# The shared expert's last 48 gate and 48 up columns in one stationary matrix, their product on partitions 64 to 127

## Chip, core and metric

One core of one Trainium2 chip (trn2). The metric is device microseconds of one execution of the whole program. The engines are named as in the profile: PE is TensorE (PEld its weight loads), DVE is VectorE, ACT is ScalarE, POOL is GpSimd, SP is SyncE.

## What is computed

The input is x of 8 x 256 tokens with 128 features. Four layers follow, each with a layer norm before it and a residual sum behind it: a state-space layer, a feed-forward layer, an attention layer with mixed heads, and the same feed-forward layer again. The feed-forward layer is a mixture of 8 experts, of which each token takes 2, plus a shared expert that every token takes; each expert has 176 inner columns:

```python
scores = jax.nn.softmax(xf @ w_router.T, axis=-1)
topk_w, topk_idx = jax.lax.top_k(scores, K)                 # K = 2 of E = 8
topk_w = topk_w / (topk_w.sum(axis=-1, keepdims=True) + 1e-20)
cw = (jax.nn.one_hot(topk_idx, E, dtype=xf.dtype) * topk_w[..., None]).sum(axis=1)
g = jnp.einsum('th,ehi->tei', xf, wg)
u = jnp.einsum('th,ehi->tei', xf, wu)
eo = jnp.einsum('tei,eih->teh', jax.nn.silu(g) * u, wd)
y = jnp.einsum('te,teh->th', cw, eo)
y = y + jax.nn.silu(xf @ wg_s) * (xf @ wu_s) @ wd_s          # the shared expert
```

## The kernel before

The feed-forward layer (feed_forward, run twice: the *first pass* and the *second pass*) takes the 2048 tokens in 4 chunks of 512 (CHUNK). The inner columns of all experts stand side by side and are cut into KT = 13 tiles of 128: tiles 0 and 1 hold the shared expert's 176 columns (SHARED = 2), padded with zeros to 256, and tiles 2 to 12 hold the routed experts' 8 x 176 columns. So tile 1 has 48 columns of weights and 80 of zeros. Chunks and tiles are counted from 0; n = c * KT + k numbers the tiles of a pass.

Every engine has a program of its own, in an order written out by hand, and meets the others at counting semaphores. A tile passes through the engines like this:

- PE, gate (line 1384) and up (line 1394): the tile's gate and up columns times the chunk's 512 tokens, into one of two gate banks (g_bank) and one of three up banks (u_bank) of PSUM. Each product is three matmuls (split3, lines 189 to 191): weights and tokens are kept as a high and a low part, and high by high, high by low, and low by high are summed.
- ACT, gated (line 1105): silu of the gate bank into SG. A gate bank may be written again when its silu is done: gate(n) waits for silu of tile n - 2.
- DVE, product (line 723): for routed tiles first the multiplication of SG by the experts' weights (line 729; SPREAD is a PSUM bank in which PE has transposed these weights), then SG times the up bank into HF (line 733). up(n) waits for the product of tile n - 3.
- ACT, high_part (line 1111): the rounded high part HH of HF (line 1115). POOL, low_part (line 362): the rest HL (line 364).
- PE, down (line 1404): the down-projection of the tile, three matmuls again, summed over the 13 tiles in bank 6. It comes LAG = 3 tiles behind the gate, so beside tile 1 of a chunk stands the down-projection of tile 11 of the chunk before.

PE's order in a chunk is gate(k), up(k), at some k four transposes or the router's matmuls for the next chunk, and down(n - 3). What differs between chunks is the side work: in chunk 0 DVE and POOL still make the layer norm of later chunks (tile_statistics, means; POOL's deviations, lines 317 and 318), ACT switches its table to exp for the routing and back (line 1103), and DVE makes the routing weights; in the last chunk of the first pass the attention layer's start is mixed in.

side_by_side lays the weights out on the host; one DMA each brings the gate, up and down weights in, and they are split into high and low parts once, for both passes.

Of the kernel before, what the change touches and what calls it, by code (L numbers as in the profile page):

```python
# [34 lines left out]
SHARED = math.ceil(FF / P)  # L35
LAG = 3
# [33 lines left out]
def build(nc, x, w_in_out, w_ssm, w_ssm_out, ssm_cols, log_gamma, w_router, w_gate, w_up, w_down,  # L70
          w_qkv, w_pre, w_post, w_attn_out, b_attn_out, rope, ident, expert_no, out):
    with ExitStack() as ctx:
# [194 lines left out]
        def g_bank(n):  # L267
            return bank[n % 2]

        def u_bank(n):  # L270
            return (bank[5], bank[2], bank[3])[n % 3]
# [35 lines left out]
        def _(pool):  # L307
# [40 lines left out]
            def feed_forward(f):  # L348
# [13 lines left out]
                def low_part(n):  # L362
                    pool.wait_ge(G["hi"], n + 1)
                    nc.gpsimd.tensor_tensor(HL[n % 5][:, :], HF[n % 4][:, :], HH[n % 5][:, :].bitcast(F32),  # L364
                                            ALU.subtract).then_inc(G["lo"], 1)

# [67 lines left out]
        def _(dve):  # L434
# [232 lines left out]
            def feed_forward(f, ready, then=None):  # L667
# [55 lines left out]
                def product(c, k):  # L723
                    n = c * KT + k
                    dve.wait_ge(G["silu"], n + 1)
                    if k >= SHARED:
                        if k == SHARED:
                            dve.wait_ge(G["cw"], c + 1)
                        link(nc.vector.tensor_tensor(SG[n % 3][:, :], SG[n % 3][:, :], SPREAD, ALU.mult))  # L729
                    if n >= 4:  # L730
                        dve.wait_ge(G["lo"], n - 3)
                    dve.wait_ge(G["u"], n + 1)
                    nc.vector.tensor_tensor(HF[n % 4][:, :], SG[n % 3][:, :], u_bank(n)[:, :],  # L733
                                            ALU.mult).then_inc(G["h"], 1)
# [156 lines left out]
        def _(act):  # L891
# [198 lines left out]
            def feed_forward(f, then=None):  # L1090
# [14 lines left out]
                def gated(n):  # L1105
# [3 lines left out]
                    nc.scalar.activation(SG[n % 3][:, :], g_bank(n)[:, :], ACT.Silu).then_inc(G["silu"], 1)  # L1109

                def high_part(n):
# [3 lines left out]
                    nc.scalar.copy(HH[n % 5][:, :], HF[n % 4][:, :]).then_inc(G["hi"], 1)  # L1115
# [93 lines left out]
        def _(pe):  # L1209
# [137 lines left out]
            def feed_forward(f, then=None, before=None, between=None):  # L1347
# [36 lines left out]
                def gate(c, k):  # L1384
                    n = c * KT + k
                    ks = slice(k * P, (k + 1) * P)
                    if n >= 2:
                        pe.wait_ge(G["silu"], n - 1)
# [15 lines left out]
                def down(n):  # L1404
# [5 lines left out]
                    split3(k == 0, bank[6][:, :], WDH[:, ks], WDL[:, ks], HH[n % 5][:, :], HL[n % 5][:, :],  # L1410
# [11 lines left out]
                def chunk(c):  # L1422
                    last = c == CHUNKS - 1
                    for k in range(KT):
                        n = c * KT + k
                        gate(c, k)
                        up(c, k)
# [150 lines left out]
def laid_out(L0_attn_a_u, L0_attn_a_W_in, L0_attn_a_W_out, L0_attn_a_Wp, L0_attn_a_bp, L0_attn_a_alpha_log,  # L1578
# [4 lines left out]
    def side_by_side(routed, shared):  # L1583
        per = P // E
        by_tile = np.transpose(routed.reshape(E, P, FF // per, per), (1, 2, 0, 3)).reshape(P, E * FF)
        return np.concatenate([np.pad(shared, ((0, 0), (0, SHARED * P - FF))), by_tile], axis=1)
# [4 lines left out]
    shared_down = np.pad(L0_ffn_wd_s, ((0, SHARED * P - FF), (0, 0)))  # L1591
# [8 lines left out]
        w_gate=side_by_side(L0_ffn_wg, L0_ffn_wg_s),  # L1600
        w_up=side_by_side(L0_ffn_wu, L0_ffn_wu_s),
# [28 lines left out]
```

## Time and profile before

| what | value |
|---|---|
| median of 3 runs | 633.96 us (633.65 to 634.28) |
| the profiled execution | 631.38 us, span 629.1 us |
| mean granted clock of TensorE over the span | 0.972 |
| PE matmuls | 579.1 us busy (92%), 3218 |
| PE weight loads | 496.7 us (79%) |
| DVE, ACT, POOL | 500.8 (80%), 461.0 (73%), 346.9 us (55%) |
| first pass, second pass | from about 85 to 212 us, from about 502 to 626 us |

The span goes from the first to the last instruction; the execution's time has some microseconds around it. A busy share is an average over the whole program, which has stages with different limits, so the stages of the passes are read apart. Matmuls overlap: one is written with 0.39 us, but the next starts 0.23 us after it, and so 'busy' PE only says that it never stood still.

### The profile page before, as it was taken

To read this page: it belongs to the slowest core of one execution; us is meant where nothing else is said; L and a number is where in the kernel's file an instruction comes from. 1 tells how busy PE (TensorE), PEld (TensorE's weight loads), DVE (VectorE), ACT (ScalarE), POOL (GpSimd) and SP (SyncE) were. 2 spreads that over 40 slices of the span, in tenths; PEclk is the share of its full clock that TensorE was granted. 3 is DMA by queue.
4 is the path that set the end of the run, shared out by engine and by line. 5 is a ranking of instruction groups with operands and counts; after the bars stand their busy time and mean duration, and the time that the engine had idled before them with its cause. 6 is when DMAs were issued, how large, how long until landed. Compare 5 with 4: busy or idle time off the path is not lost.

```text
span 629.1 us, 11845 instructions
## 1 busy us (share of the span) xinstructions
PE 579.1 (92%) x3218; PEld 496.7 (79%) x3218; DVE 500.8 (80%) x1223; ACT 461.0 (73%) x1164; POOL 346.9 (55%) x446
## 2 busy tenths in 40 slices
PE   4778389999999889999999999999999789999996
PEld 4654266888887668999999999999999568888884
DVE  4687978677778788999999999999888687685764
ACT  3888445766655358999999999999999457666553
POOL 3000228867575576555665556655654167775754
PEclk9988759999999999999999999999999999999999
DMA  9000010000000000000000000000000000000001
GB/s 285 6 1 0 1 34 0 2 1 1 1 1 1 0 2 0 0 2 0 0 0 0 0 0 0 0 0 1 0 1 1 1 1 1 1 17 2 17 1 33
DMA packets 8366, 6.49 MB, mean 10 GB/s; under 512 B 1296, under 2 KB 7696, under 8 KB 8336
## 3 DMA queue, kind: packets, MB, share of 16 engines
q1 hardware_dynamic: 7776, 5.67, 3.0%
q10 hardware_dynamic: 560, 0.46, 0.2%
q8 instruction: 14, 0.23, 0.2%
q14 instruction: 16, 0.13, 0.1%
HBM read 5.07 MB, written 1.05 MB: 10 GB/s over the span
## 4 chain that ended last, share of the span: by engine, by line
PE 82%; DVE 7%; ACT 5%; POOL 2%; issue 2%; DMA 1%; POOLq 0%; ACTq 0%; DVEq 0%
PE PS L1510 17%; PE PS L189 17%; PE PS L190 16%; PE PS L191 16%; PE PS L1530 9%; PE PS L1226 2%; DVE FW L456 1%; PE PS L1363 1%; POOL HL L364 1%; DVE stats L444 1%; DVE F L556 1%; DMA ID<-ident 1%; POOL rs L318 1%; PE PS L1419 1%; PE PS L1214 1%
## 5 line engine op out<-in xcount | busy, mean ns | idle before, releaser
L364 POOL TENSOR_TENSOR HL<-F,HH 128x512 fp32r<-128x512 f32 x104 | 134.3, 1293 | 63.6 <-ACT HH L1115 63.2
L420 POOL TENSOR_TENSOR F<-F,rz 128x256 f32<-128x256 f32 x128 | 78.7, 615 | 101.6 <-DVE rz L854 101.0
L1510 PE MATMUL PS<-F,FW 128*128 (+1 forms) x512 | 131.3, 380 | 0.1
L1186 ACT ACTIVATE F<-PS,nmax 128x256 f32<-128x256 f32 x256 | 120.5, 483 | 3.0 <-DVE nmax L863 3.0
L858 DVE TENSOR_TENSOR HL<-PS,HH 128x512 fp32r<-128x512 f32 x128 | 88.5, 691 | 23.0 <-ACT HH L1181 20.2
L1109 ACT ACTIVATE F<-PS 128x512 f32<-128x512 f32 x104 | 62.1, 598 | 54.4 <-PE PS L191 52.9
L729 DVE TENSOR_TENSOR F<-F,PS 128x512 f32<-128x512 f32 x88 | 60.1, 683 | 46.4 <-ACT F L1109 33.4
L189 PE MATMUL PS<-HH,VH 128*128 128x256 f32 x256 | 95.8, 374 | 0.2 <-DVE HL L858 0.2
L1510 PEld LDWEIGHTS PS<-F,FW 128*128 128x128 f32 x512 | 87.6, 190 | 7.2 <-issue 0.4
L863 DVE TENSOR_REDUCE nmax<-PS 128x2 f32<-128x512 f32 x128 | 87.1, 680 | 0.1
L1115 ACT CAST HH<-F 128x512 fp32r<-128x512 f32 x104 | 64.1, 616 | 27.4 <-DVE F L733 27.3
L1181 ACT CAST HH<-PS 128x512 fp32r<-128x512 f32 x128 | 75.3, 588 | 11.3 <-PE PS L1530 1.2
L733 DVE TENSOR_TENSOR F<-F,PS 128x512 f32<-128x512 f32 x104 | 71.2, 687 | 13.6 <-PE PS L191 6.5
L414 POOL TENSOR_TENSOR FW<-F,WPRE 128x256 f32 (+1 forms) x128 | 78.3, 613 | 3.4 <-issue 0.7
L1530 PE MATMUL PS<-ID,F 128*128 128x128 f32 x512 | 77.0, 273 | 2.4 <-POOL F L420 1.7
L190 PE MATMUL PS<-HL,VH 128*128 128x256 f32 x256 | 72.1, 282 | 0.0
L191 PE MATMUL PS<-HH,VL 128*128 128x256 f32 x256 | 71.6, 280 | 0.0
L1192 ACT ACTIVATE F<-F,rz 128x256 f32<-128x256 f32 x128 | 66.3, 518 | 0.0
L1530 PEld LDWEIGHTS PS<-ID,F 128*128 128x128 f32 x512 | 59.3, 140 | 3.2 <-POOL F L420 3.2
L869 DVE SCALAR_TENSOR_TENSOR F<-PS,WPOST,F 128x256 f32 (+1 forms) x128 | 61.5, 480 | 0.4 <-PE PS L191 0.4
L1186 ACT ACTIVATION_READ_ACCUMULATOR F<-PS,nmax 128x1 f32 x256 | 54.1, 211 | 0.0
L189 PEld LDWEIGHTS PS<-HH,VH 128*128 128x128 f32 x256 | 48.4, 189 | 4.9 <-DVE HL L858 1.7
(191 smaller groups left out, 1209.0 us busy)
## 6 DMA issues: line engine op xcount, KB each, us to landing
X<-x SPq DMA_DIRECT2D x4, 256.0 KB, 5.3
out<-X SPq DMA_DIRECT2D x4, 256.0 KB, 2.3
FW<-w_gate SPq DMA_DIRECT2D x1, 832.0 KB, 6.5
FW<-w_up SPq DMA_DIRECT2D x1, 832.0 KB, 8.1
FW<-w_down SPq DMA_DIRECT2D x1, 832.0 KB, 10.6
FW<-rope SPq DMA_DIRECT2D x1, 512.0 KB, 3.4
WQ<-w_qkv SPq DMA_DIRECT2D x1, 320.0 KB, 3.7
WS<-w_ssm ACTq DMA_DIRECT2D x1, 256.0 KB, 5.5
```

Of the source, the lines that this page charges most:

```text
L189: nc.tensor.matmul(out_ap, wh, mh, start=start, stop=False)
L190: nc.tensor.matmul(out_ap, wh, ml, start=False, stop=False)
L191: return nc.tensor.matmul(out_ap, wl, mh, start=False, stop=stop)
L364: nc.gpsimd.tensor_tensor(HL[n % 5][:, :], HF[n % 4][:, :], HH[n % 5][:, :].bitcast(F32), ALU.subtract).then_inc(G["lo"], 1)
L414: nc.gpsimd.tensor_tensor(QP[k][:, :], QT[:, bass.ts(x // HEADS, T)], WPRE[:, bass.ds(x % HEADS, 1)].broadcast_to([P, T]), ALU.mult).then_ ...
L420: nc.gpsimd.tensor_tensor(PN[k][:, T:2 * T], PN[k][:, T:2 * T], rz[k][:, 1:2].broadcast_to([P, T]), ALU.mult).then_inc(SH["pn"], 1)
L858: nc.vector.tensor_tensor(PTL[k][:, :], bank[2 + k % 2][:, :], PTH[k][:, :].bitcast(F32), ALU.subtract).then_inc(SH["lo"], 1)
L863: nc.vector.tensor_reduce(nmax[k][:, :], score_bank(k)[:, :].rearrange("p (i j) -> p i j", j=T), AX.X, ALU.max, negate=True).then_inc(SH[" ...
L1181: nc.scalar.copy(PTH[k][:, :], bank[2 + k % 2][:, :]).then_inc(SH["hi"], 1)
L1186: last = nc.scalar.activation(PN[k][:, i * T:(i + 1) * T], score_bank(k)[:, i * T:(i + 1) * T], ACT.Exp, bias=nmax[k][:, i:i + 1], accum_o ...
L1510: last = nc.tensor.matmul(score_bank(k)[:, i * T:(i + 1) * T], QP[k][:, i * P:(i + 1) * P], KF[:, bass.ts(x // HEADS, T)], start=True, sto ...
L1530: last = nc.tensor.transpose(bank[2 + k % 2][:, j * T + i * P:j * T + (i + 1) * P], PN[k][:, i * T + j * P:i * T + (j + 1) * P], ID[:, :])
```

## The change

Tile 1 of the gate weights now holds both halves of the shared expert's rest: 48 gate columns in its columns 0 to 47 and the 48 up columns in 64 to 111, each half padded with zeros to 64. One gate product gives both: gate values on partitions 0 to 63 of the gate bank, up values on partitions 64 to 127. No up-projection is issued for tile 1. ACT's silu reads partitions 0 to 63 and writes SG's partitions 64 to 127; DVE multiplies these by the up values in the same gate bank; ACT, POOL and the down-projection work on partitions 64 to 127 alone, and the down weights of tile 1 stand on rows 64 to 111. The gate bank of tile 1 is free after DVE's product, not after silu, so tile 3's gate waits for that product. DVE's waits for up-projections count one fewer per chunk (ups). On POOL, ahead of tile 1's low part, a memset of the tile idle is issued and waited for (link), and behind it POOL waits for the low part to be done. The up weights are laid out by the same function and keep 13 tiles; their tile 1 is not read.

```diff
--- before.py
+++ after.py
@@ -33,6 +33,8 @@
 E, TOPK, FF = 8, 2, 176
 KT = math.ceil((E + 1) * FF / P)
 SHARED = math.ceil(FF / P)
+SPLIT = P // 2
+BOTH = SHARED - 1
 LAG = 3
 LN_EPS = 1e-5
 EPS_A, EPS = 1e-4, 1e-12
@@ -267,6 +269,13 @@
         def g_bank(n):
             return bank[n % 2]
 
+        def ups(n):
+
+            return n // KT * (KT - 1) + (n % KT + 1 if n % KT < BOTH else n % KT)
+
+        def rows(n):
+            return slice(SPLIT, P) if n % KT == BOTH else slice(0, P)
+
         def u_bank(n):
             return (bank[5], bank[2], bank[3])[n % 3]
 
@@ -361,8 +370,13 @@
 
                 def low_part(n):
                     pool.wait_ge(G["hi"], n + 1)
-                    nc.gpsimd.tensor_tensor(HL[n % 5][:, :], HF[n % 4][:, :], HH[n % 5][:, :].bitcast(F32),
+                    r = rows(n)
+                    if n % KT == BOTH:
+                        link(nc.gpsimd.memset(idle[:, :], 0.0))
+                    nc.gpsimd.tensor_tensor(HL[n % 5][r, :], HF[n % 4][r, :], HH[n % 5][r, :].bitcast(F32),
                                             ALU.subtract).then_inc(G["lo"], 1)
+                    if n % KT == BOTH:
+                        pool.wait_ge(G["lo"], n + 1)
 
                 def chunk(c):
                     for k in range(KT):
@@ -729,9 +743,10 @@
                         link(nc.vector.tensor_tensor(SG[n % 3][:, :], SG[n % 3][:, :], SPREAD, ALU.mult))
                     if n >= 4:
                         dve.wait_ge(G["lo"], n - 3)
-                    dve.wait_ge(G["u"], n + 1)
-                    nc.vector.tensor_tensor(HF[n % 4][:, :], SG[n % 3][:, :], u_bank(n)[:, :],
-                                            ALU.mult).then_inc(G["h"], 1)
+                    if k != BOTH:
+                        dve.wait_ge(G["u"], ups(n))
+                    r, u = rows(n), g_bank(n) if k == BOTH else u_bank(n)
+                    nc.vector.tensor_tensor(HF[n % 4][r, :], SG[n % 3][r, :], u[r, :], ALU.mult).then_inc(G["h"], 1)
 
                 def chunk(c):
 
@@ -1106,13 +1121,15 @@
                     act.wait_ge(G["g"], n + 1)
                     if n >= 3:
                         act.wait_ge(G["h"], n - 2)
-                    nc.scalar.activation(SG[n % 3][:, :], g_bank(n)[:, :], ACT.Silu).then_inc(G["silu"], 1)
+                    r = rows(n)
+                    nc.scalar.activation(SG[n % 3][r, :], g_bank(n)[0:r.stop - r.start, :], ACT.Silu).then_inc(G["silu"], 1)
 
                 def high_part(n):
                     act.wait_ge(G["h"], n + 1)
                     if n >= 5:
                         act.wait_ge(G["dn"], n - 4)
-                    nc.scalar.copy(HH[n % 5][:, :], HF[n % 4][:, :]).then_inc(G["hi"], 1)
+                    r = rows(n)
+                    nc.scalar.copy(HH[n % 5][r, :], HF[n % 4][r, :]).then_inc(G["hi"], 1)
 
                 def result(c):
                     act.wait_ge(G["dn"], (c + 1) * KT)
@@ -1385,7 +1402,7 @@
                     n = c * KT + k
                     ks = slice(k * P, (k + 1) * P)
                     if n >= 2:
-                        pe.wait_ge(G["silu"], n - 1)
+                        pe.wait_ge(G["h" if (n - 2) % KT == BOTH else "silu"], n - 1)
                     else:
                         pe.wait_ge(*free_gate[n])
                     split3(True, g_bank(n)[:, :], WGH[:, ks], WGL[:, ks], XH[:, c * CHUNK:(c + 1) * CHUNK],
@@ -1407,7 +1424,8 @@
                     if k == 0 and c > 0:
                         pe.wait_ge(G["yt"], c)
                     ks = slice(k * P, (k + 1) * P)
-                    split3(k == 0, bank[6][:, :], WDH[:, ks], WDL[:, ks], HH[n % 5][:, :], HL[n % 5][:, :],
+                    r = rows(n)
+                    split3(k == 0, bank[6][:, :], WDH[r, ks], WDL[r, ks], HH[n % 5][r, :], HL[n % 5][r, :],
                            stop=k == KT - 1).then_inc(G["dn"], 1)
 
                 def turn_back(c):
@@ -1424,7 +1442,8 @@
                     for k in range(KT):
                         n = c * KT + k
                         gate(c, k)
-                        up(c, k)
+                        if k != BOTH:
+                            up(c, k)
                         if k == (4 if c == 0 else 2):
                             spread_weights(c)
                         if n >= LAG:
@@ -1580,15 +1599,19 @@
              L0_attn_b_w_out, L0_attn_b_b_out, L0_ffn_w_router, L0_ffn_wg, L0_ffn_wu, L0_ffn_wd, L0_ffn_wg_s,
              L0_ffn_wu_s, L0_ffn_wd_s):
 
-    def side_by_side(routed, shared):
+    whole = BOTH * P
+
+    def side_by_side(routed, shared, rest, other):
+
         per = P // E
         by_tile = np.transpose(routed.reshape(E, P, FF // per, per), (1, 2, 0, 3)).reshape(P, E * FF)
-        return np.concatenate([np.pad(shared, ((0, 0), (0, SHARED * P - FF))), by_tile], axis=1)
+        halves = [np.pad(w[:, whole:], ((0, 0), (0, SPLIT - (FF - whole)))) for w in (rest, other)]
+        return np.concatenate([shared[:, :whole], *halves, by_tile], axis=1)
 
     swap = np.arange(P).reshape(HEADS, 2, HD // 2)[:, ::-1].reshape(P)
     q, k, v = (L0_attn_b_w_qkv[:, n * P:(n + 1) * P] for n in range(3))
     routed_down = np.transpose(L0_ffn_wd.reshape(E, E * FF // P, P // E, P), (1, 0, 2, 3)).reshape(E * FF, P)
-    shared_down = np.pad(L0_ffn_wd_s, ((0, SHARED * P - FF), (0, 0)))
+    shared_down = np.concatenate([L0_ffn_wd_s[:whole], np.pad(L0_ffn_wd_s[whole:], ((SPLIT, SPLIT - (FF - whole)), (0, 0)))])
     named = dict(
         x=L0_attn_a_u.reshape(B * T, P),
         w_in_out=np.stack([L0_attn_a_W_in, L0_attn_a_W_out]),
@@ -1597,8 +1620,8 @@
         ssm_cols=np.stack([*L0_attn_a_bp.reshape(3, P), L0_attn_a_alpha_log, L0_attn_a_delta_bias], axis=1),
         log_gamma=np.repeat(L0_attn_a_log_gamma.reshape(1, 1), P, axis=0),
         w_router=L0_ffn_w_router.T,
-        w_gate=side_by_side(L0_ffn_wg, L0_ffn_wg_s),
-        w_up=side_by_side(L0_ffn_wu, L0_ffn_wu_s),
+        w_gate=side_by_side(L0_ffn_wg, L0_ffn_wg_s, L0_ffn_wg_s, L0_ffn_wu_s),
+        w_up=side_by_side(L0_ffn_wu, L0_ffn_wu_s, L0_ffn_wg_s, L0_ffn_wu_s),
         w_down=np.concatenate([shared_down, routed_down], axis=0),
         w_qkv=np.concatenate([q, q[:, swap], k, k[:, swap], v], axis=1),
         w_pre=np.repeat(L0_attn_b_w_pre.T, HD, axis=0),
```

What stands on PE in chunk 1 of the first pass, from tile 1's gate to the first matmul of tile 2 (XH and XL are the tokens' high and low parts; WGH, WGL the gate weights', WUH, WUL the up weights', WDH, WDL the down weights'; e0_ is the first pass). Before:

```order
L189 MATMUL PS<-XH,WGH 128x512 [waits e0_silu]
L190 MATMUL PS<-XL,WGH 128x512
L191 MATMUL PS<-XH,WGL 128x512
L189 MATMUL PS<-XH,WUH 128x512 [waits e0_h]
L190 MATMUL PS<-XL,WUH 128x512
L191 MATMUL PS<-XH,WUL 128x512
L189 MATMUL PS<-HH,WDH 128x512 [waits e0_lo]
L190 MATMUL PS<-HL,WDH 128x512
L191 MATMUL PS<-HH,WDL 128x512
L1357 MATMUL PS<-ID,FW 128x128 [waits r0_index,f0_xn]
L1357 MATMUL PS<-ID,FW 128x128 x3
L189 MATMUL PS<-XH,WGH 128x512 [waits e0_silu]
```

And in the change:

```order
L191 MATMUL PS<-XH,WGH 128x512 [waits e0_silu]
L192 MATMUL PS<-XL,WGH 128x512
L193 MATMUL PS<-XH,WGL 128x512
L191 MATMUL PS<-HH,WDH 128x512 [waits e0_lo]
L192 MATMUL PS<-HL,WDH 128x512
L193 MATMUL PS<-HH,WDL 128x512
L1374 MATMUL PS<-ID,FW 128x128 [waits r0_index,f0_xn]
L1374 MATMUL PS<-ID,FW 128x128 x3
L191 MATMUL PS<-XH,WGH 128x512 [waits e0_silu]
```

The three matmuls of the up-projection with their wait for e0_h are gone; the down-projection of tile 11 of the chunk before, the transposes of the next chunk's tokens and tile 2's gate follow tile 1's gate directly.

A little further on PE, the last transposes of the experts' weights, the down-projection of tile 12 of the chunk before, and tile 3's gate. Before:

```order
L1373 MATMUL PS<-ID,cwx 128x128 x3
L189 MATMUL PS<-HH,WDH 128x512 [waits e0_lo]
L190 MATMUL PS<-HL,WDH 128x512
L191 MATMUL PS<-HH,WDL 128x512
L189 MATMUL PS<-XH,WGH 128x512 [waits e0_silu]
```

And in the change:

```order
L1390 MATMUL PS<-ID,cwx 128x128 x3
L191 MATMUL PS<-HH,WDH 128x512 [waits e0_lo]
L192 MATMUL PS<-HL,WDH 128x512
L193 MATMUL PS<-HH,WDL 128x512
L191 MATMUL PS<-XH,WGH 128x512 [waits e0_h]
```

The order is the same; the gate waits for e0_h, the products, in place of e0_silu.

On POOL, from the weights of chunk 1's experts (end of chunk 0) into chunk 1. Before:

```order
L338 TENSOR_TENSOR rt<-rt,topw 128x32 [waits r0_mask,r0_top]
L338 TENSOR_TENSOR rt<-rt,topw 128x32
L345 TENSOR_TENSOR cwx<-rt 128x512 [waits e0_cw,pool_done]
L364 TENSOR_TENSOR HL<-F,HH 128x512 [waits e0_hi] x5
L357 TENSOR_SCALAR FW<-X,mv,rs 128x128 [waits deviation_ready,f0_turned]
```

And in the change:

```order
L354 TENSOR_TENSOR cwx<-rt 128x512 [waits e0_cw,pool_done]
L376 TENSOR_TENSOR HL<-F,HH 128x512 [waits e0_hi] x2
L375 MEMSET idle 128x3 [waits e0_hi]
L376 TENSOR_TENSOR HL<-F,HH 64x512 [waits pool_done]
L376 TENSOR_TENSOR HL<-F,HH 128x512 [waits e0_hi,e0_lo]
L376 TENSOR_TENSOR HL<-F,HH 128x512 [waits e0_hi]
L366 TENSOR_SCALAR FW<-X,mv,rs 128x128 [waits deviation_ready,f0_turned]
```

The third of the five low parts is tile 1's: it has 64 partitions now, a memset with a wait ahead of it, and the low part behind it waits for it.

## Rows read from the trace of the kernel before

**Rows 1.** Stages of the passes: stretch, length; busy us of each engine, clock, DMA.

```profile
core 0: us, PE busy (x) PEld busy (x) DVE busy (x) ACT busy (x) POOL busy (x), PEclk, DMA share, GB/s
102.00:192.00 90.00, 90.00 (x415) 73.40 (x415) 65.64 (x167) 58.70 (x100) 65.28 (x61) 1.00 0.00 1
518.00:620.00 102.00, 102.00 (x471) 83.33 (x470) 70.65 (x159) 64.45 (x111) 70.65 (x64) 1.00 0.03 9
```

**Rows 2.** The chain that ended last, by engine, from the page.

```profile
PE 82%; DVE 7%; ACT 5%; POOL 2%; issue 2%; DMA 1%; POOLq 0%; ACTq 0%; DVEq 0%
```

**Rows 3.** PE's waits, both passes: us in total, times, longest.

```profile
PE PS L189 <- POOL HL L364: 2.4, 4, 1.1
PE PS L1214 <- DVE FW L456: 1.2, 1, 1.2
...
PE PS L189 <- POOL HL L364: 3.0, 5, 1.1
```

**Rows 4.** Timeline, chunk 0, first pass: start, us, engine, line, operation, [idle before <- releaser].

```profile
91.03 1.28 ACT L1103 ACT_TABLE_LOAD   x1
...
96.21 1.63 DVE L444 BATCH_NORM_STATS2 stats<-X 128x6 f32<-128x128 f32 x8
...
98.61 0.25 POOL L317 TENSOR_SCALAR ve<-mv 128x8 f32<-128x8 f32 x1 [1.17 <-DVE mv L450]
...
98.94 1.67 POOL L318 TENSOR_TENSOR rs<-ve,root 128x8 f32<-128x8 f32 x1
...
100.57 2.59 POOL L364 TENSOR_TENSOR HL<-F,HH 128x512 fp32r<-128x512 f32 x2
...
101.89 0.50 PE L189 MATMUL PS<-HH,WDH 128*128 128x512 f32 x1 [1.06 <-POOL HL L364]
...
102.23 0.40 PE L190 MATMUL PS<-HL,WDH 128*128 128x512 f32 x1
```

**Rows 5.** Timeline, chunk 1 of the first pass: PE from tile 1's up-projection to tile 2's gate.

```profile
120.99 0.39 PE L189 MATMUL PS<-XH,WUH 128*128 128x512 f32 x1
120.99 0.19 PEld L190 LDWEIGHTS PS<-XL,WUH 128*128 128x128 f32 x1
...
121.67 0.40 PE L189 MATMUL PS<-HH,WDH 128*128 128x512 f32 x1
...
122.14 0.39 PE L191 MATMUL PS<-HH,WDL 128*128 128x512 f32 x1
...
122.37 0.60 PE L1357 MATMUL PS<-ID,FW 128*128 128x128 f32 x4
...
122.72 0.48 PE L189 MATMUL PS<-XH,WGH 128*128 128x512 f32 x1
```

**Rows 6.** Timeline, chunk 1: low part of tile 11, product and low part of tile 1, tile 3's gate.

```profile
119.38 1.30 POOL L364 TENSOR_TENSOR HL<-F,HH 128x512 fp32r<-128x512 f32 x1 [0.61 <-ACT HH L1115]
...
121.97 0.69 DVE L733 TENSOR_TENSOR F<-F,PS 128x512 f32<-128x512 f32 x1 [0.63 <-ACT F L1109]
...
124.89 1.30 POOL L364 TENSOR_TENSOR HL<-F,HH 128x512 fp32r<-128x512 f32 x1 [0.18 <-ACT HH L1115]
...
125.33 0.40 PE L189 MATMUL PS<-XH,WGH 128*128 128x512 f32 x1
```

**Rows 7.** Timeline, chunk 0 of the second pass: product of tile 1, tile 3's gate, first down-projection.

```profile
507.08 0.65 DVE L733 TENSOR_TENSOR F<-F,PS 128x512 f32<-128x512 f32 x1
...
507.77 0.39 PE L189 MATMUL PS<-XH,WGH 128*128 128x512 f32 x1
...
509.97 0.50 PE L189 MATMUL PS<-HH,WDH 128*128 128x512 f32 x1 [0.66 <-POOL HL L364]
```

**Rows 8.** Timeline, chunk 1: tile 1's down-projection, and the first matmuls behind the router's.

```profile
128.82 0.40 PE L189 MATMUL PS<-HH,WDH 128*128 128x512 f32 x1
...
130.33 0.47 PE L189 MATMUL PS<-XH,WGH 128*128 128x512 f32 x1
130.64 0.40 PE L190 MATMUL PS<-XL,WGH 128*128 128x512 f32 x1
```

**Rows 9.** Timeline, last chunk of the first pass: a multiplication of DVE ahead of its normalisation.

```profile
189.35 0.69 DVE L729 TENSOR_TENSOR F<-F,PS 128x512 f32<-128x512 f32 x1 [0.68 <-ACT F L1109]
```

## The prediction

> **What bounds the kernel now.** I read the busy shares of the stages first, then TensorE's waits, then single tiles in order of time. In the middle of both feed-forward passes PE is busy in every microsecond (90.00 of 90.00 us and 102.00 of 102.00 us), at a granted clock of 1.00, while DVE, ACT and POOL are busy for 63 to 73% [rows 1]. The chain that ended last is 82% PE [rows 2]. PE's waits inside the passes are few: 2.4 and 3.0 us in all for POOL's low parts HL, and 1.2 us once for DVE [rows 3]. Where they lie matters. In chunk 0 of a pass PE's last stop is the down-projection of tile 2 (tiles and chunks are counted from 0), which waited 1.06 us for POOL until 101.89 us; the next waits are in the last chunk and in the tail. So chunks 1 to 3 run at PE's speed, and chunk 0 up to about 102 us runs at the speed of a chain through the other engines.
>
> That chain is the one to follow [rows 4]: ACT's table load for the routing exponentials (91.03), DVE's statistics (96.21), POOL's deviations (98.61 to 100.61), POOL's low part of tile 2 behind them in its queue (100.57), PE's down-projection of tile 2 (101.89). No step of it reads the up-projection of tile 1.
>
> **The change part by part.**
>
> *Removed: three matmuls in each of 4 chunks of 2 passes, 24 in all.* In chunk 1 the up-projection of tile 1 starts at 120.99 and the next matmul behind it at 121.67, so it takes 0.68 us, 0.23 us per matmul [rows 5]. A matmul is written with 0.39 to 0.40 us, but the next one starts after 0.23; this pitch is what the path pays. I take 0.69 us (three pitches of 0.23). In six chunks it lies on PE's path: 6 x 0.69 = 4.1 us. In the two chunks 0 it gains nothing, because PE then waits longer for the same result of POOL.
>
> *The stored weights* cost nothing: the padded arrays keep their 13 tiles, so loads and splits into high and low parts stay; tile 1 of the up weights is prepared and not used.
>
> *Tile 3's gate now waits for the product of tile 1, not for its silu.* In chunk 1 that product runs from 121.97 to 122.66; tile 3's gate starts at 125.33 and would start 0.7 us earlier, at 124.6 [rows 6]. Slack 1.9 us, cost nothing. The worst place is chunk 0 of the second pass: tile 3's gate, at 507.77 now, could go 0.69 us earlier, at 507.08, but the product ends only at 507.08 + 0.65 = 507.73. PE stands there some 0.7 us, a new wait, and starts tile 3 about where it does now; its first down-projection waits for POOL until 509.97 in any case [rows 7].
>
> *What is late next.* With 0.69 us less of PE work ahead of it, the down-projection that stands behind tile 1 (that of tile 11 of the chunk before) asks for its low part at 120.99 instead of 121.67. POOL is done with it at 119.38 + 1.30 = 120.68 [rows 6]. Slack 0.3 us, the smallest I found in chunks 1 to 3; I cost it at nothing, and if it fails it takes back a few tenths in two chunks.
>
> *POOL's memset and its wait for its own work.* A small operation of POOL is 0.25 us and the dependent one behind it starts 0.08 us later [rows 4], so at most 0.25 + 2 x 0.08 = 0.4 us per chunk. The low part of tile 1 ends at 124.89 + 1.30 = 126.2 and its down-projection starts at 128.82, after the change at 128.1 [rows 6, 8]: hidden by 1.9 us. In chunk 0 POOL stands idle for 1.17 us behind it [rows 4]: hidden too. Without that cover it would be 8 x 0.4 = 3 us.
>
> *Half-height work on ACT, DVE and POOL* still has 512 elements per partition, so I cost it as now; these engines have a quarter of idle time or more [rows 1]. The product of tile 1 no longer waits for an up-projection; that gives DVE slack, not PE.
>
> *Added: a change of PE's shape.* The down-projection of tile 1 now uses 64 rows of the array, between matmuls of 128 rows. No row of this kernel shows 64 rows, so I bound it. A gain I exclude: time goes with columns (four transposes of 128 columns take 0.35 us, 122.37 to 122.72 [rows 5]), and they stay at 512. The low end is nothing: going from 512-column matmuls into transposes keeps the pitch of 0.23 us, 122.14 to 122.37 [rows 5]. The high end is that PE empties at each change and starts anew: a matmul's written 0.40 us less its pitch of 0.23 us is 0.17 us for emptying, and the first matmul after a stop takes 0.34 us to the next (101.89 to 102.23 [rows 4]), 0.11 us over the pitch. That is 0.28 us per change, 0.56 us for in and out, 6 x 0.56 = 3.4 us. The nearest row is a return from another form without a wait: the first wide matmul behind the router's narrow ones takes 0.31 us (130.33 to 130.64), 0.08 us over the pitch [rows 8]. I take 0.08 us per excursion: 6 x 0.08 = 0.5 us.
>
> The Trainium skill speaks against the change here: TensorEngine Tiling (Array Packing), section Tiling Modes, says that changing the tiling mode, not just the tile, drains the TensorE. By that rule the high end holds, and the saving would be 4.1 - 3.4 = 0.7 us; no run here shows it yet.
>
> **The sum.** 4.1 - 0.5 = 3.6 us. The profiled execution took 631.38 us (span 629.1), 2.6 us under the median of the runs; the difference carries over to the median: 633.96 - 3.6 = 630.36, so **630.3 us**. What lies between and behind the passes is only shifted. The last chunk of the first pass has PE wait 1.2 us for DVE's normalisation [rows 3], but DVE itself stands for 0.68 us waiting for silu, and so for PE, just before it [rows 9]; it moves along.
>
> **The rivals.**
>
> 1. *PE empties at both changes.* 633.96 - 0.7 = 633.3 us, no change that can be measured. For it: nothing shows that loads and matmuls go on overlapping across shapes. Against it: the forms that do change in this trace pay 0 to 0.08 us [rows 5, 8]. Chance 0.22.
>
> 2. *Slower: in the 64-row shape the weight load no longer hides under the matmul before.* Then, beside emptying (0.56 us), the second and third matmul each wait 0.19 us for their weights: 0.56 + 0.38 = 0.94 us per chunk against 0.69 us saved, 6 x 0.25 = 1.5 us slower, 635.5 us. It decides from 0.69 us per excursion on. Against it: now a load of 0.19 us starts together with a matmul (both at 120.99) and is through before the next one, 0.23 us later [rows 5]. Chance 0.07. The Trainium skill, TensorE: Matmul & The Clock Gate, Part 3, says that a weight load overlaps matmuls in flight only when their row groups differ; the trace disagrees for full height, where this load lies under a matmul on the same rows.
>
> 3. *Chunk 0 gains too,* because the chain [rows 4] hangs on PE after all: 8 x 0.69 - 8 x 0.08 = 4.9 us, 629.1 us. Against it: every link named above is on another engine. Chance 0.06.
>
> 4. *Half of the saving is given back* at a low part or a product that now comes late (slack 0.3 us at the tightest place): about 632.2 us. Chance 0.05.
>
> **How the numbers follow.** My forecast has the remaining 0.60; its own range is 629.8 (no cost of the shape) to 631.5 us (0.28 us per excursion). About 0.2% (1.27 us) is what a measurement of this kernel can tell from no change. Faster by more than that (below 632.69 us): forecast, rivals 3 and 4, and a little of rival 1, 0.74. Same: 0.19. Slower: 0.07. The range goes from 629.0, just beyond rival 3, to 633.3 us, rival 1.
>
> **What would show it.** Right: chunks 1 to 3 of both passes 0.6 to 0.7 us shorter each, 3.6 us together; the first matmul of tile 1's down-projection and the first one behind it within 0.1 us of the usual pitch; POOL's deviations and the down-projection of tile 2 in chunk 0 where they are now; in chunk 0 of the second pass a new wait of about 0.7 us for tile 1's product. Wrong: a pitch of 0.4 us or more at the 64-row matmuls or next to them, new waits of PE for HL in chunks 1 to 3, or a granted clock below 1.00 in the passes.

## The result and the profile after

| | before | after |
|---|---|---|
| median of the runs, us | 633.43 (631.98 to 634.28, 6 runs) | 627.08 (626.65 to 627.39, 6 runs) |
| ratio, 95% interval | | 0.9915 [0.9897, 0.9933] |
| profiled execution: time, span, us | 631.38, 629.1 | 627.39, 625.6 |
| mean granted clock | 0.972 | 0.967 |

By the ratio, the kernel became faster by 5.4 us (633.43 x 0.0085) in runs of the two side by side; the two medians lie 6.35 us apart, which the interval holds too. The forecast was 3.6 us, at 630.3 us, and the result lies 1.9 us under the low end of the range. Two later comparisons of unchanged copies gave 0.9941 [0.9928, 0.9954] and 0.9936 [0.9916, 0.9956], 3.7 and 4.1 us, and the forecast's own ratio is 630.3 / 633.96 = 0.9942. So the range was missed, the later comparisons come near the size, and the terms behind it were not met, as the rest shows.

The page of the changed kernel, busy times and the chain by engine [rows 2]:

```profile
PE 575.5 (92%) x3194; PEld 489.3 (78%) x3194; DVE 500.0 (80%) x1223; ACT 463.3 (74%) x1164; POOL 348.3 (56%) x454
...
PE 80%; DVE 8%; ACT 5%; issue 3%; POOL 2%; DMA 1%; POOLq 0%; ACTq 0%; DVEq 0%
```

The windows of the passes of the changed kernel, columns as in [rows 1], show the same full PE at full clock:

```profile
102.00:192.00 90.00, 89.89 (x412) 71.86 (x411) 67.05 (x173) 59.71 (x100) 65.39 (x63) 1.00 0.00 1
518.00:616.00 98.00, 98.00 (x449) 78.66 (x448) 68.33 (x155) 62.64 (x106) 68.79 (x65) 1.00 0.03 9
```

PE's waits in the changed kernel, first pass (the first two lines), then the start of the second pass and the pass itself:

```profile
PE PS L191 <- POOL HL L376: 2.5, 4, 1.0
PE PS L1437 <- ACT FW L1136: 0.8, 1, 0.8
...
PE PS L191 <- POOL HL L376: 3.4, 5, 1.0
PE PS L1380 <- ACT FW L1114: 2.0, 1, 2.0
PE PS L1437 <- ACT FW L1136: 0.7, 1, 0.7
PE PS L191 <- DVE F L749: 0.2, 1, 0.2
```

Against [rows 3], the 1.2 us for DVE's normalisation is gone, and nothing new of its size has come. The expected new wait for tile 1's product is the last line, 0.2 us where 0.7 was expected.

The timeline of chunk 0, first pass, of the changed kernel answers to [rows 4]:

```profile
94.19 0.10 POOL L375 MEMSET idle<- 128x3 f32 x1
...
94.37 1.28 POOL L376 TENSOR_TENSOR HL<-F,HH 64x512 fp32r<-64x512 f32 x1
...
95.71 0.49 PE L191 MATMUL PS<-HH,WDH 64*128 64x512 f32 x1 [0.38 <-POOL HL L376]
...
100.07 0.50 PE L191 MATMUL PS<-HH,WDH 128*128 128x512 f32 x1 [1.03 <-POOL HL L376]
```

The pass itself begins 1.93 us earlier here (its first gate at 84.26 us against 86.19), and with it the down-projection of tile 2 comes 1.82 us earlier (100.07 against 101.89), after a wait of 1.03 us as before. Chunk 0 gained nothing. The memset puts the low part of tile 1 off by 0.18 us (94.19 to 94.37) and PE waits 0.38 us for that low part; the wait of 1.03 us at tile 2 behind it covers this.

The timeline of the changed kernel at tile 1's down-projection, chunk 1 (the first six lines), and the way out of it in the last chunk (the last three):

```profile
126.08 0.39 PE L193 MATMUL PS<-XH,WUL 128*128 128x512 f32 x1
126.39 0.18 PEld L191 LDWEIGHTS PS<-HH,WDH 64*128 64x128 f32 x1 [0.36 <-issue]
126.40 0.49 PE L191 MATMUL PS<-HH,WDH 64*128 64x512 f32 x1
126.73 0.39 PE L192 MATMUL PS<-HL,WDH 64*128 64x512 f32 x1
126.73 0.18 PEld L193 LDWEIGHTS PS<-HH,WDL 64*128 64x128 f32 x1
126.96 0.39 PE L193 MATMUL PS<-HH,WDL 64*128 64x512 f32 x1
...
184.64 0.39 PE L193 MATMUL PS<-HH,WDL 64*128 64x512 f32 x1
184.96 0.50 PE L191 MATMUL PS<-XH,WGH 128*128 128x512 f32 x1
185.29 0.39 PE L192 MATMUL PS<-XL,WGH 128*128 128x512 f32 x1
```

Read the distances of starts. Into the 64-row shape: 126.08 to 126.40 is 0.32 us, then 0.33 us to the next, against a pitch of 0.23: 0.19 us too much. Inside, 126.73 to 126.96 is the usual 0.23, and the load of the third matmul starts together with the second. Out of it, 0.32 and 0.33 us again. In and out cost 4 x 0.095 = 0.38 us where the forecast took 0.08.

**Where the time went, by stretches.** I cut each trace at starts of PE's matmuls: A, to the first gate of the first pass; B, chunk 0, to the second chunk's group of router matmuls; C, to the last chunk's spread of routing weights; D, to the pass's last down-projection; E, to the first gate of the second pass (attention and what lies around it); F, chunk 0 of the second pass; G, the rest of that pass to its last down-projection. Each number is a difference of two such starts, in us. Nine of the fourteen profiles are listed; full height is the second of its two.

| kernel | A | B | C | D | E | F | G |
|---|---|---|---|---|---|---|---|
| before | 86.19 | 20.68 | 75.63 | 27.97 | 291.81 | 20.08 | 101.01 |
| before, third time | 86.29 | 20.71 | 75.66 | 27.96 | 293.92 | 20.64 | 101.05 |
| after | 84.26 | 20.78 | 74.32 | 27.24 | 292.44 | 20.71 | 100.07 |
| after, third time | 84.13 | 20.79 | 74.34 | 27.21 | 292.38 | 20.78 | 100.12 |
| merged tile, full height | 85.36 | 20.80 | 73.55 | 28.24 | 292.44 | 20.61 | 98.93 |
| before, tile 1 at 64 rows | 83.22 | 20.69 | 76.45 | 27.08 | 293.87 | 20.63 | 102.24 |
| before, two tiles at 64 rows | 84.33 | 20.72 | 77.55 | 27.46 | 292.37 | 20.68 | 103.72 |
| before, POOL waits twice | 84.11 | 20.71 | 75.66 | 26.41 | 292.27 | 20.52 | 101.04 |
| full height, POOL waits twice | 83.74 | 20.77 | 73.55 | 26.42 | 291.78 | 20.79 | 98.95 |

What the change touches, by the two third times: B +0.08, C -1.32, D -0.75, F +0.14, G -0.93, together -2.8 us. The rest of the difference between any two executions lies in A and E, which the change leaves alone, and these differ between executions of one and the same kernel as well.

### The profile page after: what moved, and what is told of

Its sections match the earlier page's. It is cut to its first block, busy times and chain, and to the rows that moved or that the text cites. A ratio compares the mean times of both kernels' runs of the same rounds, so it can differ in the third digit from the quotient of the medians.

```text
span 625.6 us, 11811 instructions
## 1 busy us (share of the span) xinstructions
PE 575.5 (92%) x3194; PEld 489.3 (78%) x3194; DVE 500.0 (80%) x1223; ACT 463.3 (74%) x1164; POOL 348.3 (56%) x454
## 4 chain that ended last, share of the span: by engine, by line
PE 80%; DVE 8%; ACT 5%; issue 3%; POOL 2%; DMA 1%; POOLq 0%; ACTq 0%; DVEq 0%
PE PS L1529 17%; PE PS L191 16%; PE PS L192 16%; PE PS L193 16%; PE PS L1549 9%; PE PS L1243 1%; PE PS L1380 1%; DVE FW L470 1%; POOL HL L376 1%; DVE stats L458 1%; DMA ID<-ident 1%; DVE F L570 1%; POOL rs L327 1%; PE PS L1437 1%; PE PS L1488 1%
## 5 line engine op out<-in xcount | busy, mean ns | idle before, releaser
L376 POOL TENSOR_TENSOR HL<-F,HH 128x512 fp32r<-128x512 f32 (+1 forms) x104 | 134.6, 1296 | 59.2 <-ACT HH L1132 58.1
L1125 ACT ACTIVATE F<-PS 128x512 f32<-128x512 f32 (+1 forms) x104 | 62.2, 598 | 54.9 <-PE PS L193 53.6
L743 DVE TENSOR_TENSOR F<-F,PS 128x512 f32<-128x512 f32 x88 | 60.2, 685 | 44.9 <-ACT F L1125 35.6
L1132 ACT CAST HH<-F 128x512 fp32r<-128x512 f32 (+1 forms) x104 | 64.3, 618 | 27.6 <-DVE F L749 27.0
L749 DVE TENSOR_TENSOR F<-F,PS 128x512 f32<-128x512 f32 (+1 forms) x104 | 71.3, 687 | 12.5 <-ACT F L1125 5.1
```

The lines of the kernel that those rows point to most:

```text
L376: nc.gpsimd.tensor_tensor(HL[n % 5][r, :], HF[n % 4][r, :], HH[n % 5][r, :].bitcast(F32), ALU.subtract).then_inc(G["lo"], 1)
```

## The experiments

**1. Both kernels again, unchanged, twice.** No edit. The expectations:

> The kernel before, unchanged. The trace of the change stands 1.9 us ahead of that of before already at the start of the first pass, in a stage that the change does not touch, because PE's wide matmuls reach their pitch of 0.23 us at 15.4 us instead of 20.3 us. Theory A (that is chance of one execution, and the measured gain of 5.4 us to 6.3 us is partly a run-to-run difference in when the clock rises): the runs of before spread over 2 us or more, and in this profile the first pass starts at another time than 86.2 us, by up to 2 us. Theory B (it belongs to the program): the spread stays under 1 us and the first pass starts at 86.2 us again.

> The change, unchanged. Both theories: 627.1 us within 0.5 us. Theory A: its profile, too, may show the first pass start up to 2 us later than 84.3 us, and its runs spread. Theory B: the start is at 84.3 us again.

> The kernel before again, for its stages. Theory clock (the stages that the change does not touch differ from execution to execution by when PE's clock falls and rises: until the first gate 84.1 or 86.2 us, in the attention layer 249.8 or 251.4 us, from it to the second pass 14.0 or 14.5 us): the four chunks of both passes take what they took in the two traces there are, within 0.1 us, and these other stages take other values again. Rival (the program sets them): pairs as in one of the two traces.

> The change again, for its stages. Theory clock: chunks as in the two traces there are (chunk 1 22.25, chunk 2 29.07, to the last transposes 23.02, to the last down-projection 27.2 and 25.76 us), and the stages outside may differ, the attention layer too can take 251.4 us. Rival (with the change the attention layer always meets a full clock): 249.78 us a third time. The sum of the passes is 2.8 us under before in either case.

Measured: the copies of before 631.48 us (ratio 0.9995 [0.9983, 1.0007]) and 633.17 us (1.0011 [0.9999, 1.0023]); the copies of after 628.29 us (0.9941 [0.9928, 0.9954]) and 628.39 us (0.9936 [0.9916, 0.9956]). The changed kernel had been expected within 0.5 us of 627.1 us and came 1.2 and 1.3 us above it. The stretches of the passes repeat to 0.06 us, but for F, which was 20.08 and 20.64 us in two executions of before. A and E do not repeat. A falls into two groups, and the kernel before into both, as theory A had it: in the five profiles with A at 85.3 us or more, the wide matmuls of the state-space layer start 0.43 us apart until 19.5 to 21.2 us; in the nine with A at 84.4 us or less they start 0.23 us apart from about 15.5 us on. Two of the three profiles of before are in the first group, all three of after in the second. The granted clock reads 1.00 there in both groups, so the rows do not name the cause. For E these windows of the third before (columns as in [rows 1]) show why:

```profile
236.00:240.00 4.00, 2.81 (x14) 2.47 (x15) 2.79 (x6) 3.00 (x10) 4.00 (x7) 0.86 0.00 0
238.00:242.00 4.00, 4.00 (x17) 3.72 (x18) 2.13 (x5) 2.50 (x8) 2.75 (x6) 0.61 0.00 0
240.00:244.00 4.00, 4.00 (x22) 3.68 (x21) 2.27 (x5) 2.10 (x7) 1.22 (x3) 0.72 0.00 0
```

PE is not quite full ahead of attention, which begins at 238.6 us here, and between 238 and 242 us the granted clock is 0.61 on average, most of it at the lower level of 1.2 GHz. Attention then takes 251.4 us. In the first profile of before, attention begins at 238.5 us after the same work, and the same windows are at 2.4 GHz:

```profile
236.00:240.00 4.00, 2.94 (x19) 2.61 (x20) 2.70 (x7) 2.86 (x10) 3.89 (x7) 1.00 0.00 0
238.00:242.00 4.00, 4.00 (x29) 3.79 (x29) 3.26 (x7) 3.41 (x12) 3.08 (x6) 1.00 0.00 0
```

There attention takes 249.8 us. Of the 14 profiles of this study, 4 of the 7 without the merged tile and 1 of the 7 with it have the slow entry (251.0 to 251.4 us for attention; the others have 249.8, among them all three of the changed kernel, as the rival in the last expectation had it). Whether the change moves these odds or the executions merely fell so can't be told from so few. The mean granted clock of the single runs gives a hint: 75 of 89 later executions of before have 0.967, as its two profiles with the slow entry, and the others 0.969 to 0.972 (0.972 in the profile without it), while all 11 at full height (experiment 2) have 0.968, as their two profiles without it. That would make the slow entry the usual case before the change and a rare one after it, worth up to 1.6 us; but the mean does not tell where in the program the clock was low, so this is not shown.

**2. The merged tile at full height.** The excursion to 64 rows is taken out, the removed up-projection stays removed. The 64 lower rows are multiplied by stored zeros of the weights; the two buffers that would hold nothing yet at the first chunk are cleared once.

```diff
+            nc.gpsimd.memset(HH[1][0:SPLIT, :].bitcast(F32), 0.0)
+            nc.gpsimd.memset(HL[1][0:SPLIT, :].bitcast(F32), 0.0)
...
-                    split3(k == 0, bank[6][:, :], WDH[r, ks], WDL[r, ks], HH[n % 5][r, :], HL[n % 5][r, :],
+                    split3(k == 0, bank[6][:, :], WDH[:, ks], WDL[:, ks], HH[n % 5][:, :], HL[n % 5][:, :],
```

> The change, with the down-projection of tile 1 on all 128 rows (rows 0 to 63 of its weights are zeros; the buffers' lower halves hold older finite values, and one pair is set to zero at the start). No 64-row shape is left on PE. Theory shape (each change of shape costs 0.19 us, as the trace of the change shows at 126.40 and 184.96 us, 0.38 us per excursion): 6 x 0.38 = 2.3 us faster than the change, 624.8 us. Rival (the shape's gaps are covered by other waits): no difference, 627.1 us.

> The changed kernel with the down-projection of the merged tile at full height, a second time, beside the other three. Theory: 6 x 0.69 = 4.1 us less TensorE time than before, less 0.3 for a longer wait for DVE's normalisation (1.5 us): 3.8 us, ratio 0.994, with the granted clock in the stages that the change leaves alone moving that by 1 to 2 us either way (0.992 the first time). Rival (full height gains something beyond the passes every time): 0.992 again, with the stages ahead of and between the passes shorter than in the kernel before in this profile too.

Measured: 627.30 us, 0.9920 [0.9906, 0.9934], and 627.27 us, 0.9916 [0.9902, 0.9929]. Against the third before, C is 2.11 us and G 2.12 us shorter: 3 x 0.70 and 3 x 0.71. The removed triple is worth its three pitches. Against the third after, C is 0.79 us shorter (two excursions lie in it) and G 1.19 us (three): 0.40 us each. But D became 1.03 us longer, and PE's waits in this kernel's first pass have the line for it:

```profile
PE PS L1233 <- DVE FW L472: 1.5, 1, 1.5
```

The wait that the changed kernel had lost is back, at 1.5 us. So the 624.8 us expected for full height did not come, and the ratio of the second run was the rival's 0.992, not the 0.994 of the passes.

**3. The kernel before with 64 rows for one tile, and for two.** Before the change, tile 1 holds the shared expert's last 48 columns in its lower half and padding in the upper one, so nothing is lost with it; what the second tile leaves out stands in its expectation.

```diff
+                    r = slice(0, P // 2) if k == SHARED - 1 else slice(0, P)
-                    split3(k == 0, bank[6][:, :], WDH[:, ks], WDL[:, ks], HH[n % 5][:, :], HL[n % 5][:, :],
+                    split3(k == 0, bank[6][:, :], WDH[r, ks], WDL[r, ks], HH[n % 5][r, :], HL[n % 5][r, :],
```

For two tiles the condition reads `k in (SHARED - 1, 6)`.

> The kernel before, with only the down-projection of tile 1 cut to rows 0 to 63 (the tile's 48 weights stand there); the up-projection and everything else stay. It adds the change of shape alone. Theory shape: 6 x 0.38 = 2.3 us slower than before, about 635.7 us. My prediction's price of 0.08 us per excursion: 0.5 us slower, 633.9 us. Emptying in full, 0.56 us per excursion: 3.4 us slower, 636.8 us.

> The kernel before with the down-projections of two tiles of each chunk (tile 1, which the change shortens, and tile 6) at 64 rows; for tile 6 the products of its upper 64 rows are left out of the sum, so half of that tile's share of the output is missing. Theory (each change of height costs TensorE 0.19 us, 0.38 us per way in and out): a chunk takes 0.7 to 0.8 us more than before in the second and third chunks (0.3 to 0.4 with one tile), in all 8 x 0.38 = 3.0 us at most over the run with one such tile, less what lies under waits for GpSimd, so 634 to 635 us. Rival (the cost belongs to tile 1's place or is paid once a chunk): the second and third chunks stay within 0.1 us of the run with one tile, 632 us.

Measured: 632.07 us, 1.0001 [0.9984, 1.0018], and 635.71 us, 1.0059 [1.0046, 1.0072]. With one tile C grows by 0.79 us (two excursions) and G by 1.19 us (three), 0.40 us each, the same as in experiment 2 by the opposite way. The second tile adds 1.10 us to C (three more), 0.38 to D (one) and 1.48 to G (four): 0.37 us each. The price is paid for each way in and out, at a tile in the middle of the chunk as well:

```profile
138.88 0.40 PE L191 MATMUL PS<-XH,WUL 128*128 128x512 f32 x1
139.21 0.50 PE L189 MATMUL PS<-HH,WDH 64*128 64x512 f32 x1
139.55 0.39 PE L190 MATMUL PS<-HL,WDH 64*128 64x512 f32 x1
139.78 0.39 PE L191 MATMUL PS<-HH,WDL 64*128 64x512 f32 x1
140.09 0.50 PE L189 MATMUL PS<-XH,WGH 128*128 128x512 f32 x1
140.43 0.39 PE L190 MATMUL PS<-XL,WGH 128*128 128x512 f32 x1
```

(Timeline of the kernel with two tiles, at tile 6.) Starts are 0.33, 0.34, 0.23, 0.31 and 0.34 us apart: four steps with 0.08 to 0.11 us too much, one without. With one tile at 64 rows D fell by 0.88 us: the wait for the normalisation is gone here too. That leaves the passes 1.1 us longer; that the time did not rise at all, where 635.7 us was expected, they do not explain (A was 83.22 us in this profile).

**4. What the lost wait is.** The timelines of the last chunk of the first pass, DVE's first normalisation and POOL's low parts beside it. Of the kernel before:

```profile
188.97 2.56 POOL L364 TENSOR_TENSOR HL<-F,HH 128x512 fp32r<-128x512 f32 x2
190.68 2.66 DVE L456 TENSOR_SCALAR FW<-X,mv,rs 128x128 f32<-128x128 f32 x4
191.99 1.26 POOL L364 TENSOR_TENSOR HL<-F,HH 128x512 fp32r<-128x512 f32 x1 [0.46 <-ACT HH L1115]
```

Of the kernel after:

```profile
186.04 2.56 POOL L376 TENSOR_TENSOR HL<-F,HH 128x512 fp32r<-128x512 f32 x2
187.92 1.53 DVE L470 TENSOR_SCALAR FW<-X,mv,rs 128x128 f32<-128x128 f32 x4
189.23 1.36 POOL L376 TENSOR_TENSOR HL<-F,HH 128x512 fp32r<-128x512 f32 x1 [0.64 <-ACT HH L1132]
```

The same four tiles take 2.66 us in the one and 1.53 us in the other. In the one POOL works through nearly all of it; in the other it stands still for 0.64 us in the middle. Tile by tile it is sharper; the first and the fourth tile of the kernel before, and the fourth of the kernel after:

```profile
190.68 0.94 DVE L456 TENSOR_SCALAR FW<-X,mv,rs 128x128 f32<-128x128 f32 x1
192.05 1.28 DVE L456 TENSOR_SCALAR FW<-X,mv,rs 128x128 f32<-128x128 f32 x1
...
189.12 0.33 DVE L470 TENSOR_SCALAR FW<-X,mv,rs 128x128 f32<-128x128 f32 x1
```

In the kernel before, the first tile starts during a low part that ends at 191.53 us and is done 0.09 us behind it; the fourth starts 0.06 us after the low part of 191.99 us has begun and is done 0.08 us behind its end. In the kernel after, the fourth starts 0.11 us ahead of that low part and takes 0.33 us, as a tile does that meets none. In all fourteen profiles every tile of the normalisations in stretch D that took over 0.4 us ended 0.08 to 0.09 us behind the end of a low part. So DVE's instruction is not slow but stands until POOL's is done. To try whether POOL's work is what holds DVE up, POOL was held until DVE had written these four tiles, first in the kernel before and in the full-height one.

```diff
                 def low_part(n):
+                    if f == 0 and n == (CHUNKS - 1) * KT + 4:
+                        pool.wait_ge(NB["xn"], 1)
                     pool.wait_ge(G["hi"], n + 1)
```

> The kernel before, with one more wait on POOL: in the last chunk of the first pass the low part of tile 4 starts only when DVE's normalisation for the attention layer is done. Theory collision (DVE's four normalisations take 2.66 us instead of 1.1 us because POOL works on its low parts in the same time, and PE waits 1.2 us for them at the fifth tile; the change, which comes there later against POOL, meets it in a pause and does not wait): the four take 1.1 to 1.2 us, PE's wait there is under 0.2 us, and the stage from the last chunk's transposes of the weights to the pass's last down-projection shrinks from 27.97 to about 26.8 us; the whole is 1.2 us faster than before. Rival (the normalisation is slow for another reason): the wait stays at 1.2 us or more, no gain or a loss.

> The change with the down-projection of tile 1 on all 128 rows, and with the same wait on POOL. Theory collision: PE's wait of 1.5 us in the last chunk of the first pass goes, 1.3 us faster than full height alone, about 626.0 us, the fastest of all. Rival: 627.3 us as full height alone, or slower.

Measured: 632.48 us, 1.0008 [0.9989, 1.0028], and 629.94 us, 0.9970 [0.9958, 0.9983], so no gain (D 28.52 us, where 26.8 was expected), and a loss for the full-height one (D 30.08 us). The timeline of the latter tells where the wait went:

```profile
185.70 1.11 DVE L474 TENSOR_SCALAR FW<-X,mv,rs 128x128 f32<-128x128 f32 x4
...
186.89 4.03 POOL L380 TENSOR_TENSOR HL<-F,HH 128x512 fp32r<-128x512 f32 x3 [1.40 <-DVE FW L474]
...
188.05 3.22 DVE L474 TENSOR_SCALAR FW<-X,mv,rs 128x128 f32<-128x128 f32 x4
...
193.86 0.66 PE L1441 MATMUL PS<-ID,FW 128*128 128x128 f32 x4 [2.05 <-ACT FW L921]
```

The first four tiles are done in 1.11 us; POOL's three low parts, held back, now lie on the second four, which take 3.22 us and make PE wait 2.05 us through ACT. Behind that wait the matmul starts were 0.39 to 0.43 us apart until 197.97 us, at a granted clock of 0.50 (194.6 to 198 us), then 0.23 again, which cost this profiled run another 1.5 us (8 steps in 3.38 us instead of 1.84). So one wait moved the collision. With a second one, a low part later, none is left:

```diff
+                    if f == 0 and n == (CHUNKS - 1) * KT + 5:
+                        pool.wait_ge(NB["xn"], 2)
```

> The kernel before with the same two waits on GpSimd in the last chunk of the first pass. Theory: TensorE's wait of 1.2 us for the normalisation goes, the stretch takes 26.8 us (27.97 before), the time falls by 1.2 us (ratio 0.998, hardly to be told from 1): the collision's price is the same without the change. Rival: the wait comes back at another place, the stretch stays at 28 us or above, no gain.

> The changed kernel with the down-projection of the merged tile at full height (zeros in the lower rows of HH and HL), and GpSimd held, in the last chunk of the first pass, both until DVE has written its first four normalised tiles and, one low part later, until it has written the second four. Theory (DVE's normalisation takes 1.11 us alone and 2.7 to 3.2 us beside GpSimd's low parts): both normalisations take 1.1 us, TensorE waits for neither DVE nor ScalarE there, the stretch from the spread matmuls to the pass's last down-projection falls from 28.24 us (run with full height alone) to about 26.7; the sum over the stages against the kernel before is 6 x 0.69 + 1.2 = 5.3 us, ratio 0.9916. Rival (whatever is moved, a wait of 1 to 2 us stays in that stretch, as with one wait): 28 us or more in the stretch, ratio 0.994 or above; a low part that comes late would show as a TensorE wait on HL there.

Measured: the kernel before 629.62 us, 0.9962 [0.9947, 0.9978]; the full-height one 626.10 us (623.55 to 626.58), 0.9897 [0.9879, 0.9914], the lowest time of this study. The timeline of the full-height one:

```profile
186.24 1.11 DVE L476 TENSOR_SCALAR FW<-X,mv,rs 128x128 f32<-128x128 f32 x4
...
187.43 1.28 POOL L382 TENSOR_TENSOR HL<-F,HH 128x512 fp32r<-128x512 f32 x1 [1.40 <-DVE FW L476]
...
188.58 1.11 DVE L476 TENSOR_SCALAR FW<-X,mv,rs 128x128 f32<-128x128 f32 x4
...
189.77 2.55 POOL L382 TENSOR_TENSOR HL<-F,HH 128x512 fp32r<-128x512 f32 x2 [1.06 <-DVE FW L476]
```

Both groups take 1.11 us, D falls to 26.41 and 26.42 us in the two kernels, 1.56 us under the kernel before and 1.82 under the full-height one, and no low part is late. That POOL's work beside it holds this normalisation up is thereby shown, by taking it away and by moving it. Both kernels gained 0.7 to 1.0 us more than their passes show (2.4 against 1.7 us; 6.5 against 5.5), a surplus as in the comparisons of the change.

## Why the prediction was right and wrong

*Right: the removed triple.* 0.69 us in each of six chunks was expected on PE's path, and 0.70 to 0.71 us came out with the height left alone (experiment 2). Chunk 0 gained nothing, as the chain of [rows 4] said, and rival 3 is out. So is rival 4: no low part is waited for in chunks 1 to 3, and the one product that is waited for costs 0.2 us. The memset, the wait of POOL for itself and the half-height work of the other engines cost nothing that the stretches show beyond the 0.08 and 0.14 us of the chunks 0 (B and F); the low part behind the tightest slack of 0.3 us was not late.

*Wrong: the step "I take 0.08 us per excursion".* It cost 0.37 to 0.40 us, 6 x 0.39 = 2.3 us where 0.5 stood. Both ends of the bound, 0 and 0.56 us, hold it. The row chosen as nearest, the return from the router's narrow matmuls, kept all 128 rows and so did not show this change; the other end, PE emptying at each change, was the nearer one with 0.28 us each against 0.19 measured. The forecast's own sign of being right, a pitch within 0.1 us of the usual one, holds to the letter and was too coarse: each step is 0.09 to 0.10 us too long, and there are four of them. The Trainium skill, TensorEngine Tiling (Array Packing), section Tiling Modes, says that a change of mode drains the TensorE. The trace agrees in part: the load of the first 64-row matmul waits 0.36 us and starts only at 126.39, while the loads inside the triple start under the matmul ahead of them; but that first matmul starts 0.07 us ahead of the modelled end of the one before it (126.08 + 0.39), so that PE empties in full is not shown. Rival 1, which made the drain cost 0.56 us, was 0.17 us too dear. Rival 2 is out: inside the triple the loads go on hiding.

*Wrong: the step "it moves along".* PE's 1.2 us for DVE's normalisation was taken to shift with the rest. It is no fixed stop but a collision of DVE with POOL, and the excursion at tile 1 of the last chunk shifted the two against each other: counted from the start of D, DVE's first tile starts at 8.17 us in every profile without 64 rows at tile 1 and at 8.55 to 8.56 us in those with them, while the low part that it meets ends at 9.03 us in the kernel before and at 9.07 us with only the 64 rows added. The wait is 0 in all five profiles with 64 rows at tile 1, 1.2 to 1.5 us in those at full height without a hold on POOL. This gave back 1.2 us of what the excursions took.

*The sum.* 6 x 0.69 = 4.1, less 6 x 0.39 = 2.3, plus 1.2 for the lost wait is 3.0 us; the stretches show 2.8. The two errors, 1.8 one way and 1.2 the other, largely cancel, so that the forecast of 3.6 us looks better than its reasons were. That the later comparisons, 3.7 and 4.1 us, lie so near it is luck: the passes gave 2.8 us, and the rest came from stages that were no term.

*Wrong: the step "What lies between and behind the passes is only shifted".* It put the stages outside the passes at nothing and took the sum off 633.96 us, the median of three runs; the range was missed by this. The runs show 3.7 to 5.4 us by their ratios, so 0.9 to 2.6 us come from outside the passes. In the profiles they lie in A and E, where A varies by 3.1 us and E by 2.2 us between executions, between copies of before too (A 84.12 to 86.29, E 291.81 to 293.99). Later medians of the same kernel were 632.3, 632.1 and 632.1 us, 1.7 to 1.9 us under the start of the sum.

*What stays open.* Why the median gain exceeds that of the passes every time is not settled: what decides which of its two groups A falls into and whether attention begins at the lower clock, and whether the change has a part in it, no run here separates.

## What to carry to other kernels

A stationary matrix with fewer rows among full ones has a price for each way in and out, 0.4 us here; if the unused rows can be zeros, full height is cheaper than the excursion, since the pitch is the same. A wait that looks like a dependence may be a collision of two engines in time: compare the duration of the late instruction at several places, one instruction at a time, before assuming that it only shifts. And a gain of a few microseconds is to be read by stages that the change touches, since untouched stages differ by as much from one execution to the next.

## What was not expected of the hardware

A change between 128 and 64 rows costs PE about 0.19 us (0.32 and 0.33 us between starts instead of twice 0.23), while three 64-row matmuls in a row keep the pitch of 0.23 us and hide their loads. DVE's multiply by a column takes 0.33 to 0.35 us for a tile of 128x128 and 1.11 us for four; a tile of stretch D that starts while POOL subtracts a 128x512 tile, half a microsecond or more ahead of its end, stands until 0.08 to 0.09 us behind that end or that of the next subtraction, so that four took 1.4 to 3.2 us; POOL's own 1.26 to 1.36 us hardly shows it. The profile books this as busy time of DVE, and the wait appears on PE, the engine behind it. The lower clock at the start of attention, 0.61 over 4 us in the profile shown, is there in some executions and absent in others of one kernel and costs 1.6 us.
